# Two moves at the chunk borders of a two-layer graph kernel: attention rows scaled out of the banks by ScalarE with x2 added later by VectorE, and the low part of V computed behind the block transposes

### What does this kernel compute?

```python
def _L0_gnn_ref(x, real_edge_mask, fake_edge_mask, W1, b1, W2, b2):
    _, idx = jax.lax.top_k(fake_edge_mask.astype(jnp.float32), N_NEIGHS)   # 16
    niche_feat = x[idx]
    hidden = x + jnp.sum(niche_feat, axis=1) / N_NEIGHS
    return jax.nn.relu(hidden @ W1 + b1) @ W2 + b2

def _L1_gnn_ref(neuron_states, adjacency, Wq, Wk, Wv):
    q, k, v = (neuron_states @ W.T for W in (Wq, Wk, Wv))
    mask = adjacency.T
    scores = jnp.where(mask, q @ k.T, NEG)
    attn = jnp.where(mask, jax.nn.softmax(scores, axis=1), 0.0)
    return attn @ v

h = jnp.maximum(_layernorm(x, axis=-1), 0.0)
x = x + _L0_gnn_ref(h, adj, adj, W1, b1, W2, b2)
h = jnp.maximum(_layernorm(x, axis=-1), 0.0)
x = x + _L1_gnn_ref(h, adj, Wq, Wk, Wv)        # the x added here is called x2 below
```

### Which lines change?

In layer 0 the end of VectorE's chunk is put in another order: the transposes of chunk c+1 come ahead of the low part of V of chunk c-1. In layer 1 the finished rows leave their banks in two steps. VectorE computes the reciprocals of the row sums ahead of step 0 (one strided operation over the four banks instead of four), ScalarE scales the four row tiles out of the banks into `o_out` after its first exponential, and VectorE adds x2 in place at steps 3 to 6. TensorE's next products wait for ScalarE's four reads. The old form stays for the last chunk. In the DMA queue the store of the rows and the load of x2 move from behind the second load of the adjacency to behind the fourth.

```diff
@@ layer 0, vector chunk
             if more:
                 thresholds(c + 1)
+            if more:
+                transpose_chunk(c + 1)
             if not first:
                 v_low(c - 1)
-            if more:
-                transpose_chunk(c + 1)
@@ layer 1
+    pv_all = mem.banks[:, 0:TC, :]
+    r_ready, pv_read = sem("r_ready"), sem("pv_read")
+    ADD_AT = [3, 4, 5, 6]
@@ sync
         def load_chunk(c, between):
-            load_adj(c, 0, 0)
-            load_adj(c, 1, 1)
-            between()
-            for n in range(2, LOADS):
+            for n in range(LOADS):
+                if n == 4:
+                    between()
                 load_adj(c, n, n % 2)
@@ vector
-        rs_seq = Chain(dve, rs_chain, 2)
+        rs_seq = Chain(dve, rs_chain, 1)
-        def rows_out(c):
+        def row_scale(c):
             dve.wait_ge(pv_done, KT * (c + 1))
             rs_seq.begin(c)
-            for t in range(TC):
-                last = nc.vector.tensor_scalar(r_sum[:, t, 0:1], pv_ps[t][:, D:D + 1], TINY, v_scale[:, 0:1],
-                                               ALU.max, ALU.mult)
-            rs_seq.then(last)
-            rs_seq.then(nc.vector.reciprocal(r_sum[:, :, 1], r_sum[:, :, 0]))
+            rs_seq.then(nc.vector.tensor_scalar(r_sum[:, :, 0], pv_all[:, :, D], TINY, v_scale[:, 0:1],
+                                                ALU.max, ALU.mult))
             rs_seq.end()
+            nc.vector.reciprocal(r_sum[:, :, 1], r_sum[:, :, 0]).then_inc(r_ready, 1)
+
+        def add_x2(c, t):
+            dve.wait_ge(pv_read, TC * c + t + 1)
+            if t == 0:
+                dve.wait_ge(x2_loaded, 16 * (c + 1))
+            nc.vector.tensor_tensor(o_out[:, t, :], o_out[:, t, :], x2_in[:, t, :], ALU.add).then_inc(out_ready, 1)
+
+        def rows_out(c):
+            row_scale(c)
+            dve.wait_ge(r_ready, c + 1)
@@ vector chunk
             for k in range(AHEAD):
                 shift(c, k)
+            if not first:
+                row_scale(c - 1)
             for k in range(KT):
...
-                if not first and k == 0:
-                    rows_out(c - 1)
+                if not first and k in ADD_AT:
+                    add_x2(c - 1, ADD_AT.index(k))
@@ scalar
+        def rows_scaled(c):
+            act.wait_ge(r_ready, c + 1)
+            if not is0(c):
+                act.wait_ge(out_stored, 16 * c)
+            for t in range(TC):
+                nc.scalar.activation(o_out[:, t, :], pv_ps[t][:, 0:D], ACT.Copy, scale=r_sum[:, t, 1:2])\
+                    .then_inc(pv_read, 1)
@@ scalar chunk
                 exps(c, k)
+                if not first and k == 0:
+                    rows_scaled(c - 1)
@@ tensor, values
             if k == 0 and not is0(c):
-                pe.wait_ge(out_ready, TC * c)
+                pe.wait_ge(pv_read, TC * c)
```

### What did one profiled run look like?

One profiled execution on the slowest core, in us unless ns is written; L12 is line 12 of the kernel. 1 busy time (PEld: TensorE's weight loads), 2 busy tenths in 40 slices (PEclk: granted clock), 3 DMA queues, 4 the chain that ended last, 5 costly groups with the idle time before them and its releaser, 6 DMA issues.

```text
span 1307.6 us, 20523 instructions
## 1 busy us (share of the span) xinstructions
PE 1150.6 (88%) x6801; PEld 699.3 (53%) x6801; DVE 1025.4 (78%) x1706; ACT 636.0 (49%) x847; POOL 499.7 (38%) x419
## 2 busy tenths in 40 slices
PE   0668796979787889988999999999999999989998
PEld 0324252525343445534665665666675666656677
DVE  7998979797888987388877777778768777767763
ACT  4755444444353532221654554545546545535567
POOL 5424524343333332000543443443434434434456
PEclk9987898979898989999999999999999999989999
DMA  9965251414151502011001101001001001010010
GB/s 221 218 180 129 65 114 64 112 64 112 64 136 40 141 3 65 1 57 49 25 25 49 34 25 48 24 24 56 24 16 56 27 23 53 24 49 26 16 33 17
DMA packets 80990, 82.12 MB, mean 63 GB/s; under 512 B 3617, under 2 KB 74546, under 8 KB 80946
## 3 DMA queue, kind: packets, MB, share of 16 engines
q1 hardware_dynamic: 80946, 81.56, 23.9%
HBM read 68.96 MB, written 12.58 MB: 62 GB/s over the span
## 4 chain that ended last, share of the span: by engine, by line
PE 64%; DVE 19%; issue 9%; DMA 5%; ACT 1%; DVEq 1%; SPq 0%; ACTq 0%
PE banks L1280 25%; PE banks L1292 9%; PE banks L1294 9%; PE banks L1296 9%; DVE small L552 7%; PE banks L806 7%; DMA adj_pair<-in_adj 4%; DVE small L504 4%; DVE big L515 2%; PE banks L873 2%; DMA h2t<-in_x 1%; PE banks L836 1%; PE banks L846 1%; PE banks L1264 1%; DVE v_lo L470 1%
## 5 line engine op out<-in xcount | busy, mean ns | idle before, releaser
L1067 POOL TENSOR_TENSOR small<-small 128x512 f16<-128x512 f32 x256 | 297.8, 1163 | 424.7 <-ACT small L1227 424.1
L1280 PE MATMUL banks<-small,h2t 128*128 128x512 f16 x1536 | 377.6, 388 | 22.0 <-DVE big L1108 18.9
L1221 ACT ACTIVATE small<-small,exp_bias,exp_scale 128x512 f32<-128x512 f32 x256 | 207.6, 811 | 287.7 <-DVE small L1142 287.5
L806 PE MATMUL banks<-small,big 128*128 128x512 f16 x1024 | 264.4, 413 | 76.7 <-DVE small L552 75.0
L1108 DVE SCALAR_TENSOR_TENSOR big<-adj_pair,banks 128x512 f32<-128x512 uint8 x256 | 175.8, 687 | 140.4 <-PE banks L1280 138.5
L1292 PE MATMUL banks<-v_hi,small 128*128 128x257 f16 x1024 | 280.3, 274 | 3.2 <-DVE rows_b L1159 3.2
L1296 PE MATMUL banks<-v_hi,small 128*128 128x257 f16 x1024 | 280.2, 274 | 0.0
L1294 PE MATMUL banks<-v_lo,small 128*128 128x256 f16 x1024 | 279.8, 273 | 0.0
L1280 PEld LDWEIGHTS banks<-small,h2t 128*128 128x128 f16 x1536 | 151.5, 99 | 172.7 <-DVE big L1108 26.7
L806 PEld LDWEIGHTS banks<-small,big 128*128 128x128 f16 x1024 | 101.6, 104 | 228.6 <-DVE small L552 105.5
L552 DVE SCALAR_TENSOR_TENSOR small<-small,j_col,big 128x512 f16<-128x512 f32 x256 | 208.8, 877 | 4.8 <-DVE big L515 3.6
(11 more groups left out here) (128 smaller groups left out, 845.7 us busy)
## 6 DMA issues: line engine op xcount, KB each, us to landing
adj_pair<-in_adj SPq DMA_DIRECT2D x32, 512.0 KB, 3.5
big<-in_adj SPq DMA_DIRECT2D x32, 512.0 KB, 9.4
adj_pair<-in_adj SPq DMA_DIRECT2D x64, 256.0 KB, 2.7
h2t<-in_x SPq DMA_DIRECT2D x8, 512.0 KB, 11.6
h_scratch<-big SPq DMA_DIRECT2D x8, 512.0 KB, 7.3
small<-h_scratch SPq DMA_DIRECT2D x8, 512.0 KB, 12.1
rows_a<-in_x SPq DMA_DIRECT2D x8, 512.0 KB, 4.6
x_scratch<-rows_b SPq DMA_DIRECT2D x8, 512.0 KB, 3.3
```

The source lines that it names most:

```text
L806: last = nc.tensor.matmul(res_ps[:, h, :], h_j[:, k, s, h * P:(h + 1) * P], st[:, k % ST_RING, :], start=(k == 0 and s == 0), stop=False)
L1067: nc.gpsimd.tensor_tensor(p_lo[:, slot, :], p_32[:, slot, :], p_hi[:, slot, :], ALU.subtract)\
L1221: nc.scalar.activation(p_32[:, slot, :], p_32[:, slot, :], ACT.Exp, bias=exp_bias[:, :], scale=exp_scale[:, :])\
L1280: last = nc.tensor.matmul(qk_ps[turn(k) % QK_RING], h2t[:, h, s, k * P:(k + 1) * P], t_q[:, h, u, :], start=(n == 0), stop=(n == 5))
```

### How fast was the old version?

| what | value |
|---|---|
| median of 3 runs | 1308.66 us |
| profiled execution, its own time | 1309.42 us |
| its span | 1307.6 us |
| PE busy | 1150.6 us (88%) |
| DVE busy | 1025.4 us (78%) |
| ACT busy | 636.0 us (49%) |
| chain that ended last | PE 64%, DVE 19%, issue 9%, DMA 5% |
| 60 to 620 us (mostly layer 0) | PE 474.4 us, DVE 470.6 us busy of 560 |
| 620 to 1300 us (layer 1) | PE 658.1 us, DVE 500.9 us busy of 680 |
| DVE idle before v_lo until ScalarE's v_hi (60 to 612 us) | 37.3 us in 7 waits, longest 5.7 |
| DVE idle before its scans (L504) until adj_pair's DMA (60 to 612 us) | 9.6 us in 5 waits |
| PE idle before L1280 until DVE's L1108 (610 to 1300 us) | 17.8 us in 8 waits, longest 3.8 |
| PE idle before L1292 until DVE's L1159 (610 to 1300 us) | 3.2 us, once |
| granted PE clock, 706 to 708.8, 713 to 715, 717 to 719 us | 1.00, 0.50, 1.00 |

### What was expected?

A loop of waits over VectorE, TensorE and ScalarE paces layer 0 borders; TensorE paces layer 1, except at borders, where VectorE's mask delays it. Gains 18 + 15 + 1 = 34 us, taken as 32: 1277 us, range 1262 to 1294.

### What happened to the run time?

New time over old: 0.9703, so faster.

The changed kernel takes 1268.95 us (median of 4 runs, 1267.14 to 1269.92) against 1307.85 us: 38.9 us less, ratio 0.9703 (95% interval 0.9682 to 0.9725). Its profiled span is 1265.4 us against 1307.6.

A forecast was written before the change was run, and what follows sets the result against it.

The forecast's parts named there:

- 18 us to layer 0: Layer 0, six borders: 2.3 us from reordering plus 0.7 us from earlier block loads, 3.0 us each, 18 us.
- 16 to layer 1: Layer 1: six borders at 2.5 us, 15 us, plus 1 us at the last chunk's start.
- the selections are held by the thresholds: Layer 0 border: selections also need thresholds ScalarE copies until 365.65, so only about 2.3 of 4.4 us come back.
- the term for the loads: Layer 0 border: block loads issued some 5 us earlier, away from the load a scan waits for; 0.7 us added.
- 2.5 us per border: Layer 1 borders: gain from mask 1 coming earlier, partly by the clock; six borders give 15 us.
- about 1.1 that would stay at step 3: Layer 1 border: ScalarE reads four tiles, estimated 1.7 us, before copying t, so about 1.1 us of waiting remains.
- the mask of the second score tile coming 2.5 us earlier: Layer 1 border: row sums and rows, about 2.7 us, leave VectorE's stretch between masks; mask 1 comes 2.5 us earlier.
- 1 us at the last chunk's start: Layer 1, start of the last chunk: a gain of 1 us beyond the six borders.
- the few tenths that were foreseen: Layer 1, steps 3 to 6: VectorE's adds fit or cost a few tenths of a us.
- The strongest other side: ScalarE delays t, clock falls, adds overfill steps 3 and 4, layer 0 absorbs its gain: about 1318 us; slower 0.02.

### Why was the prediction right in direction and short by 7 us?

The prediction was 1277 us, range 1262 to 1294, with 32 us of gain; the kernel took 1268.95 us, 38.9 us less than before. The direction and the places were right. The main cause of the outcome is that two idle times at chunk borders are shorter: in layer 0 VectorE's wait for v_hi, the high part of V (37.3 us in all before, 6.2 after, with 17.9 us now waited for the thresholds), and in layer 1 TensorE's wait for VectorE's mask of the second score tile (2.59 us at five borders before, 0.71 after). With the layer 0 reordering alone the kernel took 1284.0 us against 1305.6 (21.6 us less), with the layer 1 move alone 1289.7 us (15.9 us less), and the sum, 37.5 us, is nearly the whole. The prediction gave 18 us to layer 0 and 16 to layer 1, and rounded the 34 down to 32. So layer 1 came out near its forecast in sum, though not in its parts, and the miss lies mainly in layer 0 and in the rounding.

**Layer 0: the selections are held by the thresholds.** The prediction said that putting the transposes into VectorE's wait for v_hi (4.45 us at the border it looked at) would bring back only about 2.3 us, since the selections also need the thresholds, which hang on TensorE. This held: in the changed kernel they wait 17.9 us in 7 waits for ScalarE's copy (2.3 to 3.5 us at six borders) and start 0.1 us behind it, where they started 2.0 to 2.4 us behind it.

**Layer 0: the term for the loads was too small.** This is the step that missed. The prediction took 0.7 us per border for block loads (2 MB of the adjacency for the next block transposes) that are issued earlier and no longer delay the load that a scan waits for. From the first selection of one chunk to that of the next the trace shows 62.9 us before (179.03 to 493.32 us, five chunks) and 58.5 after (174.70 to 467.22): 4.4 us less, where 3.0 were predicted. 2.2 are the thresholds' part. 1.6 are the wait ahead of the third scan of a chunk: before, it waited 2.51, 1.14, 1.52, 1.52 us for its load and once 1.09 us for ScalarE, afterwards for nothing. In the kernel before one such load (512 KB) was issued at 374.6 us behind 2 MB of blocks issued at 367.4, and it stands with 8.76 us in the chain of work that ended last, where loads of this kind land in a median of 3.5 us; the transposes now end so early that the blocks are issued 3.5 us ahead of the thresholds' copy (403.2 against 406.7 us). Most of the last 0.6 us is in the tail of the chunk: from the fourth scan to the end of the thresholds' copy it took 29.1 us on average before and 28.7 after. Not all of it lasts: at the last chunk's selections the changed kernel is 26.1 us ahead, at the last v_lo, the end of VectorE's layer 0, 24.2.

The test was to keep the reordering and hold the block loads until the thresholds were copied: that took 1300.8 us, so 16.8 of the 21.6 us were gone again. Ahead of the third scan VectorE waited 1.7 to 2.0 us for the load again (once 3.0 us, for ScalarE), against none; that is 2.2 us of the 3.8 by which a chunk became longer. 1.2 us more were lost in the tail, where TensorE, run dry by the scan, did its next 12 matmuls at a granted clock of 0.50 (1.2 GHz). The tail varies with the moment at which the clock falls: behind the same wait of the third scan (1.52 us) and the same idle time of TensorE (4.49 us) it was 28.3 us in the kernel before where the clock fell within the idle time and 29.6 where it fell behind it. With the loads held it fell late in all five chunks (29.5 to 30.2 us). Because of that, and since the hold puts the loads 0.6 us later than the kernel before did, 16.8 us is more than this mechanism's share of the gain. What the hold shows is that the place of the block loads decides whether the third scan waits; why the clock fell late in each held chunk stays open.

**Layer 1: the wait and the clock.** The prediction gave 2.5 us per border: 2.59 us of idle time less about 1.1 that would stay at step 3, until ScalarE has copied t (the rows times the query and key weights) out of the bank, and a part of the 1.85 us by which 18 matmuls were slow behind it. Measured: 0.71 us stay, as ScalarE's four reads take 1.55 us, near the estimated 1.7, and a chunk takes 89.07 us instead of 91.9 (2.85 us less). The two parts are told apart by a kernel that kept all of VectorE's work and its waits and only filled TensorE's gap with 12 repeated matmuls: its chunk took 90.24 us. So 1.7 us of the 2.85 are the clock, which fell to 0.50 behind an idle time of 2.6 us and stayed at 1.00 behind one of 0.7, and 1.2 us are what the shorter waits give. Where the clock had stayed up in the kernel before, at one of five such borders, there was only this part to win. At the sixth border the traces differ by 5.3 us: the idle times shrank from 3.78 and 0.86 to 1.37 and 0.85 us, and the matmuls behind them ran at full clock, where before they were 2.9 us slower. In the kernel with the layer 0 reordering alone the matmuls ran at full clock behind idle times of 3.78 and 0.86 us too, so those 2.9 us are luck. That transfers ran at the same moment did not lower the clock: at a DMA share of 0.95 the clock was 0.50 before, at 0.96 it was 1.00 with the gap filled. By the Trainium skill, page TensorE: Matmul & The Clock Gate, section What's actually happening, the throttled state is the default and activity releases it; the trace agrees, 0.50 behind the gap and 1.00 where matmuls filled it.

**Layer 1: that ScalarE must do it.** The prediction put the gain down to the mask of the second score tile coming 2.5 us earlier (it does: it starts 1.80 us behind the first one, where it started 4.40 us behind it), and that alone is not enough. With the rows kept on VectorE, one at each of steps 0 to 3, that mask held TensorE for only 0.37 us, but the kernel took 1282.0 us, 13 us more than the changed one: the products with V waited 1.97 us for the fourth row, and the clock fell behind that at three of five borders. At the first border of the changed kernel ScalarE has read all four banks by 682.9 us, and TensorE reaches the products at 688.9.

**The last chunk and the adds.** Expected was 1 us at the last chunk's start. There was none: before, TensorE waited 3.2 us there for the rows; now it waits 2.52 us for ScalarE and then 1.20 us for GpSimd, 0.5 us more. Behind the adds at steps 3 to 6 TensorE waits 0.30 us per border for a mask before the second half of t, where it did not wait before; these are the few tenths that were foreseen.

**The strongest other side** was that ScalarE's reads would delay t and the clock would fall as before, for about 1318 us. t is copied late enough to leave a wait of 0.71 us, and the clock did not fall: its mean was 1.00 from 620 to 1260 us.

### What carries over to other kernels?

Where an engine waits and then does work that doesn't depend on the wait, put that work into it; the gain is bounded by the next thing the followers need, but also ask which buffers come free earlier and which transfers then stand in nobody's way. An idle time of TensorE is to be priced with the half-clock stretch behind it, here mostly 1.7 us on top of 2.6; filling it, or shortening it to 0.7 us, kept the clock up. Banks that the next products need should be emptied by the engine that is free at that moment, even if another engine then has to finish the values.

### What did the runs show of the hardware?

At the layer 1 borders the half clock lies behind the idle time, on the matmuls that follow, and can be bought off with useless matmuls: 12 more per chunk made the kernel 5.7 us faster. It is also not certain: of 15 equal idle times of 2.6 us, five each in the kernel before, in that with the layer 0 reordering alone and in that with the block loads held as well, 13 were followed by half clock and two by full clock. Idle times of 2.0 us, in the kernel with the rows spread over steps 0 to 3, were followed by half clock three times of five, those of 0.71 us never.

VectorE's adjacency flip (L1096 before, L1098 after) took 1.38 us instead of 0.42 where it met GpSimd. At the first five layer 1 borders of the changed kernel it did so each time; at those of the kernel before the flip took 0.41 to 0.42 us. The timelines of the changed kernel, GpSimd and VectorE:

```profile
689.94 2.99 POOL L1069 TENSOR_TENSOR small<-small 128x512 f16<-128x512 f32 x2 [0.28 <-ACT small L1241]
...
690.53 1.38 DVE L1098 TENSOR_SCALAR adj_pair<-adj_pair 128x512 uint32<-128x512 uint32 x1
...
700.44 0.41 DVE L1098 TENSOR_SCALAR adj_pair<-adj_pair 128x512 uint32<-128x512 uint32 x1
```

Two of GpSimd's operations, 1.16 us each elsewhere, took 2.99 us there. By the Trainium skill, page SBUF — State Buffer, section SBUF: two separate sides, VectorE and GpSimd share a port pair under an exclusive lock, which some of VectorE's operations need, and the loser blocks. The trace agrees with such a blocking, by some 1 us at each of these borders; no run here took it away, so what it costs the kernel is not shown.
